# A chunk of nodes handled between two expert tiles instead of beside them, with fewer edge groups in the first sweep

## What was changed

The hunks below are, in this order, the schedule, ScalarE's, TensorE's and VectorE's program. Chunk 3, the second set's last, is no longer spread over tiles 5 to 7. Its whole chain runs after the matmuls of tile 7 and ahead of the transposes of tile 8, with two pairs of edge groups between its steps. Chunk 2 moves from tile 3 to tile 5, chunk 4 from tile 10 to 11, chunk 5 from tile 12 to 13. The pairs in tiles 0 to 7 are 12 instead of 16, in tiles 8 to 15 they are 15 instead of 13, and those from tile 16 on stay 7. The order of GpSimd's sends follows.

```diff
-    PAIRS_AT = (3, 2, 3, 2, 2, 2, 1, 1, 2, 2, 2, 2, 2, 1, 1, 1, 1, 2, 1, 2, 1, 0, 0, 0)
-    HEAD_U = [U0 + sum(PAIRS_AT[:v]) for v in range(NV + 1)]
+    PAIRS_AT = (2, 2, 1, 2, 1, 1, 1, 2, 2, 2, 2, 2, 2, 2, 1, 2, 1, 2, 1, 2, 1, 0, 0, 0)
+    PAUSE, PAUSE_PAIRS = X - 1, 2
+    PAUSED = CHUNKS[L0 + 1]
+    HEAD_U = [U0 + sum(PAIRS_AT[:v]) + (PAUSE_PAIRS if v > PAUSE else 0) for v in range(NV + 1)]
+    PAUSE_U = HEAD_U[PAUSE + 1] - PAUSE_PAIRS
...
-    LINEAR_AT = {v: CHUNKS[L0 + n] for n, v in enumerate((3, 5, 10, 12, 19, 21))}
+    LINEAR_AT = {v: CHUNKS[n] for n, v in ((2, 5), (4, 11), (5, 13), (6, 19), (7, 21))}
...
-    SEND_AT += [min(2 * HEAD_U[v] + n, NG) for v, n in zip(RANK_AT, (8, 5, 8, 4, NG, NG))]
+    SEND_AT += [2 * HEAD_U[6] + 5, 2 * PAUSE_U + 4, 2 * HEAD_U[12] + 4, 2 * HEAD_U[14] + 3, NG, NG]
...
+                if v == PAUSE:
+                    normalise(PAUSED)
+                    copy_turned(PAUSED)
+                    half_tanh(PAUSED)
                 tile_high(v + 1)
...
-                transpose_tile(g + 1)
+                if not paused:
+                    transpose_tile(g + 1)
...
-                tile(LOADS[v], v, beside, LINEAR_AT.get(v))
+                tile(LOADS[v], v, beside, LINEAR_AT.get(v), v == PAUSE)
+                if v == PAUSE:
+                    beside_pause = groups_from(PAUSE_U, group)
+                    for b in range(PAUSED.a, PAUSED.z):
+                        linear(PAUSED, b)
+                    beside_pause()
+                    for b in range(PAUSED.a, PAUSED.z):
+                        turn(PAUSED, b)
+                    for b in range(PAUSED.a, PAUSED.z):
+                        gate(PAUSED, b)
+                    beside_pause()
+                    rank(PAUSED)
+                    for _ in range(2 * PAUSE_PAIRS - 2):
+                        beside_pause()
+                    transpose_tile(v + 1)
...
+                if v + 1 == PAUSE:
+                    bias(PAUSED)
+                if v == PAUSE:
+                    beside_pause = groups_from(PAUSE_U, group)
+                    seen = residual(PAUSED)
+                    aggregate(mv, bn, PAUSED.a, PAUSED.z, seen)
+                    chunk_scales(PAUSED)
+                    beside_pause()
+                    logits(PAUSED)
+                    choose(PAUSED)
+                    beside_pause()
+                    place_rows(PAUSED)
+                    for _ in range(2 * PAUSE_PAIRS - 2):
+                        beside_pause()
+                    tile_low(v + 1)
```

More of the change, by code:

```diff
@@ L159, in gnn_moe_layer @@
         assert COMPLETE[c.index] + pairs_beside(c) <= COMPLETE[d.index]
-    PAIRS_AT = (3, 2, 3, 2, 2, 2, 1, 1, 2, 2, 2, 2, 2, 1, 1, 1, 1, 2, 1, 2, 1, 0, 0, 0)
-    HEAD_U = [U0 + sum(PAIRS_AT[:v]) for v in range(NV + 1)]
+    PAIRS_AT = (2, 2, 1, 2, 1, 1, 1, 2, 2, 2, 2, 2, 2, 2, 1, 2, 1, 2, 1, 2, 1, 0, 0, 0)
[3 more added lines that the diff above has]
+    PAUSE_U = HEAD_U[PAUSE + 1] - PAUSE_PAIRS
+    assert PAUSE_U >= COMPLETE[PAUSED.index] and PAUSED is SETS[1].last and PAUSED.blocks == 2
     assert HEAD_U[NV] == NP
-    LINEAR_AT = {v: CHUNKS[L0 + n] for n, v in enumerate((3, 5, 10, 12, 19, 21))}
+    LINEAR_AT = {v: CHUNKS[n] for n, v in ((2, 5), (4, 11), (5, 13), (6, 19), (7, 21))}
     RANK_AT = {v + 1: c for v, c in LINEAR_AT.items()}
@@ L559, in _ @@
             load_tile(first_rows(1))
+            ranked = RANK_AT | {PAUSE: PAUSED}
             for v in range(NV):
[L561 to L565, removed]
+                if v in ranked:
+                    store_x1(ranked[v])
+                if v - 1 in ranked and ranked[v - 1].index + 2 < len(CHUNKS):
+                    sp.wait_ge(ch.stored[ranked[v - 1].index], 32)
+                    load_x(CHUNKS[ranked[v - 1].index + 2])
                 if v < 2 * X:
@@ L1064, in transpose_tile, with tile @@
                 last.then_inc(q.tile_t, 1)
-            def tile(load, g, beside=lambda step: None, summed=None):
+            def tile(load, g, beside=lambda step: None, summed=None, paused=False):
                 w1_hi, w1_lo, w2_hi, w2_lo = parts_of(load)
@@ L1691, in _ @@
                                 seen.append(residual_block(c, b))
-                if v + 1 < AHEAD:
+                if v == PAUSE:
+                    pass
+                elif v + 1 < AHEAD:
                     tile_low(v + 1)
```

## The computation

```python
support = layernorm(x) @ weight                       # 256 x 256
msgs = support[edge_src] * edge_weight[:, None]
x = x + segment_sum(msgs, edge_dst, 3125) + bias
y = layernorm(x)
top_w, top_i = top_k(y @ Wg + bg, 2)
w = softmax(top_w)                                    # put into w_dense[node, expert]
for e in range(8):
    x = x + w_dense[:, e:e+1] * (gelu(y @ W1[e] + b1[e]) @ W2[e] + b2[e])   # 256 -> 1024 -> 256
```

## The kernel as it stood

| | before |
|---|---|
| time, median of 3 | 835.49 us |
| profiled execution, its own time | 836.56 us |
| its span | 834.5 us |
| TensorE busy | 708.3 us (85%) |
| GpSimd busy | 579.1 us (69%) |
| VectorE busy | 508.2 us (61%) |
| ScalarE busy | 364.6 us (44%) |
| TensorE's mean granted clock | 0.946 |
| row gathers (GpSimd), 392 | 409.4 us busy, 1044 ns each |
| chain that ended last | PE 48%, DMA 14%, DVE 11%, issue 10%, POOL 10% |

### Its profile

One profiled execution on the slowest core, in us unless ns is written; L12 is line 12 of the kernel. 1 busy time (PEld: TensorE's weight loads), 2 busy tenths in 40 slices (PEclk: granted clock), 3 DMA queues, 4 the chain that ended last, 5 costly groups with the idle time before them and its releaser, 6 DMA issues.

```text
span 834.5 us, 15564 instructions
## 1 busy us (share of the span) xinstructions
PE 708.3 (85%) x5265; PEld 696.4 (83%) x5265; DVE 508.2 (61%) x1457; ACT 364.6 (44%) x662; POOL 579.1 (69%) x555
## 2 busy tenths in 40 slices
PE   0069999962997998986999999999999997899990
PEld 0069998962997998986999999999999897899990
DVE  5677633433344586774337878754667798858870
ACT  4735001110342354543343645635556664567770
POOL 5677777776777777777777788777777746053353
PEclk9999999995897998988899999999999999999996
DMA  9999964993788668874888799967776874848742
GB/s 237 346 319 293 297 171 138 282 267 117 216 261 246 184 196 271 252 243 132 229 247 282 233 274 276 285 199 238 239 249 212 274 239 138 274 95 248 211 94 25
DMA packets 114704, 188.36 MB, mean 226 GB/s; under 512 B 14458, under 2 KB 86589, under 8 KB 114496
## 3 DMA queue, kind: packets, MB, share of 16 engines
q0 software_dynamic: 27168, 69.05, 28.4%
q1 hardware_dynamic: 54796, 67.31, 27.3%
q10 hardware_dynamic: 32660, 50.99, 19.7%
HBM read 134.28 MB, written 53.01 MB: 224 GB/s over the span
## 4 chain that ended last, share of the span: by engine, by line
PE 48%; DMA 14%; DVE 11%; issue 10%; POOL 10%; POOLq 2%; ACT 2%; DVEq 1%; SPq 0%; ACTq 0%
PE ps_agg L944 19%; PE ps_o L1091 12%; PE ps_h L1076 11%; DMA result<-osw,add_i 6%; DMA G<-xn_d,src_t 5%; POOL G L655 5%; POOL y_d L669 3%; DMA x_sb<-in_x 2%; PE ps_m L1003 2%; PE ps_g L1012 1%; PE ps_y L1062 1%; DVE w_lo L1381 1%; PE ps_y L1003 1%; DVE raw_bn L1227 1%; DVE h_lo L1614 1%
## 5 line engine op out<-in xcount | busy, mean ns | idle before, releaser
L655 POOL DMA_INDIRECT G<-xn_d,src_t x392 | 409.4, 1044 | 121.6 <-issue 90.2
L944 PEld LDWEIGHTS ps_agg<-S,G 128*128 128x128 f32 x1664 | 250.4, 238 | 29.2 <-issue 23.3
L944 PE MATMUL ps_agg<-S,G 128*128 128x48 f32 x1664 | 252.2, 318 | 26.3 <-DMA G<-xn_d,src_t 15.0
L862 ACT ACTIVATE hf<-ps_h,b_t 128x256 f32<-128x256 f32 x264 | 110.4, 469 | 220.6 <-PE ps_h L1076 210.5
L1076 PE MATMUL ps_h<-y_hi,w_hi 128*128 128x256 f32 x528 | 151.6, 287 | 1.8 <-DVE y_lo L1608 1.6
L1076 PE MATMUL ps_h<-y_hi,w_lo 128*128 128x256 f32 x528 | 148.5, 281 | 0.0
L1076 PE MATMUL ps_h<-y_lo,w_hi 128*128 128x256 f32 x528 | 148.0, 280 | 0.0
L1614 DVE TENSOR_TENSOR h_lo<-hf,h_hi 128x512 fp32r<-128x512 f32 x132 | 91.3, 698 | 83.1 <-ACT h_hi L865 81.2
L1381 DVE TENSOR_TENSOR w_lo<-w_raw,w_hi 128x1024 fp32r<-128x1024 f32 x104 | 124.9, 1225 | 0.8 <-ACT w_hi L818 0.4
L1091 PE MATMUL ps_o<-w_hi,h_hi 128*128 128x256 f32 x528 | 117.2, 305 | 2.5 <-DVE ost L1618 2.5
L1344 DVE TENSOR_TENSOR S<-iota_w,rel_t 128x192 f32<-128x192 f32 x104 | 36.7, 358 | 121.0 <-PE ps_agg L944 109.6
(11 more groups left out here) (215 smaller groups left out, 655.2 us busy)
## 6 DMA issues: line engine op xcount, KB each, us to landing
w_raw<-in_L_ffn_W ACTq DMA_DIRECT2D x48, 1024.0 KB, 6.6
y_d<-fill SPq DMA_DIRECT2D x30, 388.5 KB, 7.2
yg<-y_d SPq DMA_DIRECT2D x35, 259.0 KB
y_d<-fill SPq DMA_DIRECT2D x32, 259.0 KB, 10.2
G<-xn_d,src_t POOLq DMA_INDIRECT x392, 3.8
y_d<-fill SPq DMA_DIRECT2D x48, 129.5 KB, 7.3
w_raw<-in_L_ffn_W SPq DMA_DIRECT2D x4, 1024.0 KB, 13.2
r_d<-ost SPq DMA_DIRECT2D x12, 256.0 KB
```

Source lines behind the costliest of these rows:

```text
L655: pool.indirect_dma_start(G[:, k, :], None, xn_d, bass.IndirectOffsetOnAxis(src_t[:, n, c:c + 1], 0)).then_inc(main.gathered[n % NR], 16)
L862: nc.scalar.activation(hf[:, j % 2, m, :], ps_h[:, j % 2, m * T:(m + 1) * T], ACT.Gelu, bias=b1_t[:, e * KH + c:e * KH + c + 1]).then_inc( ...
L944: return nc.tensor.matmul(ps_agg[:, k // GT % 2, m * WIN:(m + 1) * WIN], G[:, k, m * 128:(m + 1) * 128], S[:, k, :], start=start, stop=stop)
```

## Forecast, written ahead of the run

TensorE and GpSimd were taken to bound the first 24 tiles together: first sweep to 358 us, pause to 390, GpSimd-paced second sweep to about 555, plus 5 and 3, tile 16 at 563 instead of 560.8, rest unchanged: 838 us, 826 to 848.

## Measured

Run time went up by 2.4%.

The kernel became slower: 854.84 us median (853.34 to 857.14) against 835.31 (median of four runs, by now), a ratio of 1.0236 (95% interval 1.0209 to 1.0263), 19.5 us. The profiled executions took 853.88 and 836.56 us, with spans of 851.8 and 834.5: 17.3 us apart. I had forecast 838.

What follows compares the result with a forecast made beforehand.

Steps and rivals of the forecast that it cites:

- the first sweep (tiles 0 to 7) with 12 pairs no longer starves TensorE: Tiles 0 to 7: 16 pairs at about 10.6 us of GpSimd each starve TensorE, 12 should not.
- the pause begins near 358 us and takes 29: Between tiles 7 and 8: serial chain from near 358 us, estimated 29 us, plus 3 until the ninth tile's first matmul.
- GpSimd paces the second sweep and gives back what the first sweep gained: Tiles 8 to 15: GpSimd needs 176 us, TensorE alone 161; starvation removed earlier returns as pause and GpSimd-bound sweep.
- the three terms: Second sweep to tile 16: GpSimd starting about 11 us earlier, 176 us of issues, then 5 plus 3 us.
- a head start of 11 us on tile 8: Start of second sweep: GpSimd begins about 11 us earlier, because it has stood waiting for the chunk.
- The 132 issues: GpSimd's issues in the second sweep: 1.33 us each, 176 us, ending about 555 us.
- the 161 that the prediction gives for TensorE alone: Second sweep by TensorE: seven tiles of 18.9, one of 15.4 and 13 for two chunks, 161 us.
- the rest after tile 16 is unchanged: After the 17th tile's start, put at 563 us instead of 560.8: no change claimed.
- The prediction's way to a faster end: Second sweep issues at 1.25 us and pause of 25 us, TensorE alone pacing: 827 us; faster given chance 0.36.

## Afterwards

### Why the prediction was wrong

The main cause of the 19.5 us is that GpSimd, which issues every gather in order, stood still ahead of sends (the DMAs that put a chunk's rows into `y_d`) whose chunks weren't ready: 14.6 us ahead of chunk 2's and 6.2 us ahead of chunk 3's, where the kernel before had no such wait until chunk 7. With the sends of chunks 2 to 5 put 2 to 4 groups later and nothing else altered, the changed kernel took 837.2 us instead of 854.8, and TensorE waited for no gather in the second sweep (tiles 8 to 15) instead of 13.4 us.

The runs side by side: how long GpSimd stood ahead of the sends of chunks 2 to 5 (from the timeline of the profiled execution; waits no longer than the usual 0.3 us are put as 0) and the median time over the kernel before measured beside it.

| kernel | stood ahead of chunks 2 / 3 / 4 / 5, us | sum | over before, us |
|---|---|---|---|
| changed kernel | 14.6 / 6.2 / 0.5 / 0 | 21.4 | 19.5 |
| chunks 2 and 3 sent later | 0 / 0.9 / 15.8 / 0 | 16.7 | 15.9 |
| pause alone, old division of pairs | 0 / 7.1 / 0 / 0 | 7.1 | 8.3 |
| chunk 2 sent later | 0 / 20.5 / 0.5 / 1.2 | 22.3 | 18.6 |
| chunk 3 sent one group later | 12.8 / 1.0 / 0.5 / 0 | 14.3 | 16.0 |
| chunks 2 to 5 sent later | 0 / 0 / 0 / 0 | 0 | 2.2 |
| chunks 4 and 5 sent later | 12.8 / 6.3 / 0 / 0 | 19.1 | 22.3 |

Whichever send it is, the time follows the sum to within 4 us. What the 2.2 us with all four sends later are was not tested.

Point by point:

- That the first sweep (tiles 0 to 7) with 12 pairs no longer starves TensorE, and that the pause begins near 358 us and takes 29: right. TensorE waited for no gather there, against 10.8 us ahead of tile 8 before. The pause began at 360.0 and took 29.0 to the next tile's transposes, and tile 8 started at 391.7 us against 390 forecast.
- That GpSimd paces the second sweep and gives back what the first sweep gained: right as a mechanism for this kernel, and the reason for the forecast of slower. From its first gather for tile 8 to its last for tile 15 GpSimd never stood longer than 0.5 us.
- The step that failed is the size of that. The forecast had GpSimd start the second sweep's issues at 379 us and end them at 555, and tile 16 follow 8 us later, at 563, only 2 us later than before. Tile 16 started at 575.7, and each of the three terms was too small. GpSimd's standing was counted as a head start of 11 us on tile 8, for which the prediction has no row. But the sends of chunk 3 came first, the first gather was issued at 384.4 us, and the head start was 7.3: 5.4 us too late. The 132 issues took 180.3 us instead of 176, 1.37 each, and ended at 564.8. From there to tile 16 it was 10.9 us instead of 8.
- No term of the forecast has GpSimd's 14.6 us ahead of chunk 2's send. With only this send later, GpSimd stood 20.5 us in the pause instead and the kernel took 854.5 us: what counts is that GpSimd came out of the pause with no group ahead. With all four sends later it had four groups more by then, the first of its gathers behind chunk 3's sends went out at 385.5 us, and TensorE, not GpSimd, set the second sweep's pace: 165 us, near the 161 that the prediction gives for TensorE alone. So that run's 837.2 us are no proof of the 838 forecast, which came from a sweep paced by GpSimd.
- On TensorE's side the missing time shows behind bursts of sends. With no lead, the groups behind a chunk's eight or four sends are those that TensorE is due to sum next: it waited until 515 and 562 us for them, and then ran at a low clock, with 3.4 to 3.6 us for the 16 matmul instructions of a group instead of 1.72. Tiles 13 and 15 took 31.8 and 26.1 us instead of 25.6 and 18.9 for tiles of their kind. These 13.4 us are another view of the same delay, and do not come on top of it.
- That the rest after tile 16 is unchanged: nearly. From there to the end of the span it was 276.1 us instead of 273.7; why wasn't tested.
- The prediction's way to a faster end, with GpSimd at 1.25 us an issue and a pause of 25 us, didn't come: the issues took 1.37 us each and the pause 29.0. By its own terms this way comes to some 822 us, not 827: tile 8 at 386 and tile 16 at 547, 13.8 us earlier than before.

The pause itself is not the main cost: nothing in it was changed when the four sends were put later, and the kernel was 2.2 us over before (0.07 to 0.49%). It isn't free for TensorE: in that run it was busy for 27.6 of the 42 us between 350 and 392 at a granted clock of 0.66, against 36.1 at 0.92 before. Tile 8 still started at 392.8 us there instead of 407.2, as the first sweep no longer starved and two pairs fewer stood ahead of it.

The Trainium skill, in "DMA: Bandwidth & Descriptors", section "Anatomy of one DMA — SWDGE (gpsimd) path", states that DMA engines don't wait on semaphores, and that a wait takes place on the issuing sequencer before dispatch. The trace agrees: GpSimd issued nothing for 14.62 us while one send waited, though gathers that needed nothing from it stood behind it. With the four sends put later, GpSimd issued twelve more gathers ahead of the same send, between 320.5 and 336.6 us, and none of them waited longer than the usual 0.3 us.

### What to carry to other kernels

When one engine issues several streams of transfers in order and has little to spare, price its standing still as time, not as a head start: put a transfer that waits for a result behind as much independent work as the buffers hold. When work is moved in time, move the points where that engine waits along with it, all of them: here moving two of four only moved the wait to the third. A sum by mean rates misses the short stretch behind a burst of other issues; ask there how many buffers the consumer still has.

### What was not expected of the hardware

The clock makes a gap dearer than its length. After the wait of 3.75 us that ended at 562.6 us, the next 16 matmul instructions of a group took 3.41 us instead of 1.72 at a granted clock of 0.53, and over 548 to 568 us the granted clock was 0.87 with TensorE busy for 15.8 of 20 us. In the pause it was 0.50 over the 20 us from 368 us on, in which TensorE's records still show 13.3 us busy.
